# Rotary attention: slots of four equal steps, one ring of four PSUM banks, input weights split in the last expert, row work of the next batch spread over the head pairs

### Which function is being tuned?

```python
x = x + 0.5 * _L0_ffn_ref(_layernorm(x), gate_weight, wi, wo)           # 8 experts, T = 2048 rows, D = 256
x = x + _L0_attn_ref(_layernorm(x), W_attn, W_out, b_out)               # the change acts here
x = x + 0.5 * _L0_ffn_ref(_layernorm(x), gate_weight, wi, wo)
x = x + 0.5 * _L1_ffn_ref(...); x = x + _L1_attn_ref(...); x = x + 0.5 * _L1_ffn_ref(...)

def _L0_attn_ref(x, W_attn, W_out, b_out):    # x: 4 x 512 x 256, 16 query heads, 4 key heads, DK = 16, DV = 64
    qkv = x @ W_attn
    q, k, v = ...                             # split by columns, by head
    q, k = _apply_rope(q, sin, cos), _apply_rope(k, sin, cos)
    scores = einsum('bkgqd,bkld->bkgql', q, k) / DK ** 0.5
    probs = softmax(scores, axis=-1)
    ctx = einsum('bkgql,bkle->bkgqe', probs, v)
    return ctx.reshape(B, L, NH * DV) @ W_out + b_out
```

### What does the change do?

In the attention phase a slot becomes four steps, each of two comparison products (A) and the two score products (S) of one key tile, with the other items between the steps. The comparison scores run one tile further ahead, so the transposition TB of a pair stands at the end of the slot before. S, T and Y share one ring of four PSUM banks in the order of the list; Y is one row tile at a time. The split of W_attn into its high and low parts is moved into the last expert of the first phase: ScalarE makes the high part before its first Gelu of that expert, GpSimd the low part after the expert's own splits. W_out is loaded at the phase's start, and GpSimd splits it in four pieces in the first two slots. Row statistics and gathered additions of the later rows are spread over steps, and GpSimd's rotation of the next batch is put one pair earlier and between its two sums of keys.

```diff
+            if split:
+
+                sp.dma_start(wa_raw[:, :, :], W_attn.rearrange("(k p) n -> p k n", p=P)).then_inc(wa_in, 16)
...
+            if split:
+                pool.wait_ge(wa_hi, 1)
+                nc.gpsimd.tensor_tensor(wa_l[:, :, :], wa_raw[:, :, :], f32(wa_h[:, :, :]), ALU.subtract).then_inc(wa_lo, 1)
...
+                if split and isinstance(e, int) and e == E - 1:
+                    act.wait_ge(wa_in, 16)
+                    nc.scalar.activation(wa_h[:, :, :], wa_raw[:, :, :], ACT.Copy).then_inc(wa_hi, 1)
...
-    SRING = 3
+    RING = 4
...
-        def ahead(j):
-            return [("A", g + 1, j)] if g + 1 < NP else []
+        def ahead(step):
+            n = NT * (g + 1) + step + 1
+            return [("A", n // NT, n % NT)] if n < NT * NP else []
 
         def turned(c, *names):
             return [("T", c, n) for n in names] if c < n_batch else []
 
-        def rows(c, half, i):
-            return [("Y", c, half, i)] if c >= 0 else []
-
-        x0, x1 = {0: (turned(b, "K1"), []),
-                  1: (turned(b + 1, "F0"), turned(b + 1, "F1")),
-                  2: (turned(b + 1, "F2"), turned(b + 1, "F4")),
-                  3: (turned(b + 1, "F6"), turned(b + 1, "F8")),
-                  4: (rows(b - 1, 1, 0), turned(b + 1, "F3")),
-                  5: (rows(b - 1, 1, 1), turned(b + 1, "F5")),
-                  6: (turned(b + 1, "F7", "F9"), rows(b, 0, 0)),
-                  7: ([], rows(b, 0, 1))}[p]
-        late = [("V", g - 1, 1)] if g else []
-        steps = ([("H", g - 2)] if g > 1 else []) + late
-        steps += (turned(b + 1, "K0") if p == PAIRS - 1 else []) + [("T", b, f"TB{p}")] + ahead(0)
-        if p == 0:
-            steps += [("I", b + 1, 0)]
-        steps += [("S", g, 0, 0), ("S", g, 0, 1), ("S", g, 1, 0)]
-        steps += ([("U", g - 1)] if g else []) + ahead(1) + ([("R", g - 1)] if g else [])
-        if p == 0:
-            steps += [("I", b + 1, 1)]
-        steps += [("S", g, 1, 1)] + x0 + [("S", g, 2, 0)]
+        def rows(c, half, *tiles):
+            return [("Y", c, half, j) for j in tiles] if c >= 0 else []
+
+        extra = {0: (turned(b, "K1"), [], [], []),
+                 1: ([], turned(b + 1, "F0"), turned(b + 1, "F1"), turned(b + 1, "F2")),
+                 2: (turned(b + 1, "F4"), turned(b + 1, "F3"), [], turned(b + 1, "F6")),
+                 3: (turned(b + 1, "F8"), turned(b + 1, "F5"), turned(b + 1, "F7"), turned(b + 1, "F9")),
+                 4: ([], rows(b - 1, 1, 0), [], rows(b - 1, 1, 1)),
+                 5: ([], rows(b - 1, 1, 2), [], rows(b - 1, 1, 3)),
+                 6: (turned(b + 1, "K0"), rows(b, 0, 0), [], rows(b, 0, 1)),
+                 7: ([], rows(b, 0, 2), [], rows(b, 0, 3))}[p]
+
+        def rows_of(step):
+            if p == 0:
+                return [("I", b + 1, step)]
+            return [("E", 2 * (PAIRS // 2 + g - 1) + step // 2)] if g <= PAIRS // 2 and step % 2 else []
+
+        def scored(k):
+            return [("S", g, k, 0), ("S", g, k, 1)]
+
+        steps = ([("H", g - 2)] if g > 1 else []) + ([("V", g - 1, 1)] if g else []) + ahead(0) + scored(0)
+        steps += rows_of(0) + extra[0] + ([("N", b + 1)] if p == 1 else [])
+        steps += ahead(1) + scored(1) + ([("U", g - 1)] if g else []) + extra[1]
+        steps += ([("R", g - 1)] if g else []) + rows_of(1)
         c, q = (g + 2) // PAIRS, (g + 2) % PAIRS
-        steps += turned(c, f"TA{q}") + ahead(2) + [("S", g, 2, 1), ("V", g, 0)] + ahead(3)
-        if p == 0:
-            steps += [("N", b + 1)]
-        steps += ([("C", g - 1)] if g else []) + [("S", g, 3, 0), ("S", g, 3, 1)] + x1
-        return steps
+        steps += ahead(2) + rows_of(2) + scored(2) + [("V", g, 0)] + turned(c, f"TA{q}") + extra[2]
+        steps += ([("C", g - 1)] if g else []) + ahead(3) + scored(3)
+        steps += rows_of(3) + extra[3]
+        c, q = (g + 1) // PAIRS, (g + 1) % PAIRS
+        return steps + turned(c, f"TB{q}")
 
     fillers = [*range(KD), *range(KD, NF, 2), *range(KD + 1, NF, 2)]
-    prologue = [("T", 0, f"F{n}") for n in fillers] + [("T", 0, n) for n in ("K0", "TA0", "TA1")]
-    prologue += [("A", 0, j) for j in range(NT)]
+    prologue = [("T", 0, f"F{n}") for n in fillers] + [("T", 0, n) for n in ("K0", "TA0")]
+    prologue += [("A", 0, j) for j in range(NT)] + [("T", 0, "TA1"), ("A", 1, 0), ("T", 0, "TB0")]
     epilogue = [("H", NP - 2), ("V", NP - 1, 1), ("U", NP - 1), ("R", NP - 1), ("C", NP - 1), ("H", NP - 1)]
-    epilogue += [("Y", n_batch - 1, 1, i) for i in range(2)]
+    epilogue += [("Y", n_batch - 1, 1, j) for j in range(NT)]
     every = prologue + [x for g in range(NP) for x in slot(g)] + epilogue
+    in_ring = [x for x in every if x[0] in "TSY"]
...
+    def bank_of(*item):
+        return in_ring.index(item) % RING
...
+        wo_raw = [cf[:, :, :].rearrange("p i (a d) -> p (i a) d", d=D),
+                  V[:, 1].rearrange("p t h c -> p (t h c)").rearrange("p (q d) -> p q d", d=D)]
+        WO_STEPS = PAIRS // 2
...
-            return S_ps if g == 0 and j % 2 else A_ps
+            return V_ps if g == 0 and j % 2 else A_ps
...
+            def split_output_weights(i):
+
+                q, raw = slice(2 * i, 2 * i + 2), wo_raw[i // 2][:, 2 * (i % 2):2 * (i % 2) + 2, :]
+                pool.wait_ge(s["wo_hi"], 1)
+                nc.gpsimd.tensor_tensor(wo_l[:, q, :], raw, f32(wo_h[:, q, :]), ALU.subtract).then_inc(s["w_lo"], 1)
+
             deviations(0)
             for q in range(1, 4):
                 moe.gather(q)
             add_bias(0)
-            pool.wait_ge(s["wo_hi"], 1)
-            nc.gpsimd.tensor_tensor(wo_l[:, :, :], wo_raw[:, :, :], f32(wo_h[:, :, :]), ALU.subtract).then_inc(s["w_lo"], 1)
-            pool.wait_ge(s["w_lo"], 2)
 
             for g in range(NP):
                 b, p = g // PAIRS, g % PAIRS
                 if g > 1:
                     context_lo(g - 2)
+                if g < WO_STEPS // 2:
+                    split_output_weights(2 * g)
+                add_keys(g, 0)
+                if g < WO_STEPS // 2:
+                    split_output_weights(2 * g + 1)
                 if b + 1 < n_batch:
-                    if p == 2:
+                    if 2 <= p < 2 + NT:
+                        rotate(*here, b + 1, p - 2)
+                        key_columns(*here, b + 1, p - 2)
+                        query_columns(*here, b + 1, p - 2)
+                    if p == 6:
                         add_bias(b + 1)
-                    if 3 <= p < 3 + NT:
-                        rotate(*here, b + 1, p - 3)
-                        key_columns(*here, b + 1, p - 3)
-                        query_columns(*here, b + 1, p - 3)
-                add_keys(g, 0)
                 if p == 0:
                     deviations(b + 1)
                 add_keys(g, 1)
...
+            act.wait_ge(s["wo_in"], 64)
+            for A in range(2):
+                last = nc.scalar.activation(wo_h[:, A * G:(A + 1) * G, :], wo_raw[A], ACT.Copy)
+            last.then_inc(s["wo_hi"], 1)
...
-                nc.scalar.activation(PT[:, f, k, :], S_ps[:, n % SRING, :], ACT.Exp, scale=SCALE).then_inc(s["ex"], 1)
+                nc.scalar.activation(PT[:, f, k, :], ring[:, bank_of("S", g, k, f), :], ACT.Exp, scale=SCALE).then_inc(s["ex"], 1)
...
+            def tile_statistics(c, j):
+
+                if c == 1:
+                    moe.add(dve, own, NT * c + j)
+                    own.wait()
+                own.mark(nc.vector.bn_stats(stats[:, j, :], X[:, (0 if c == n_batch else NT * c) + j, :]))
+                if j == NT - 1:
+                    rows_statistics(nc, dve, own, s, X, None, stats, mv, veps, begun=True)
...
+                xs = X[:, NT * b + i, :]
+                nc.vector.tensor_tensor(xs, xs, ring[:, bank_of("Y", b, half, i), 0:D], ALU.add
...
+                if what == "N" and at[0] < n_batch:
+                    rows_normalise(nc, dve, s, X, NT * at[0], mv, rstd, xn, at[0] + 1)
...
+            def free_bank(item):
+
+                n = in_ring.index(item) - RING
+                if n < 0:
+                    return
+                what, *at = in_ring[n]
                 if what == "Y":
                     pe.wait_ge(s["res"], y_turn(*at) + 1)
+                elif what == "S":
+                    g, k, f = at
+                    pe.wait_ge(s["ex"], 8 * g + 2 * k + f + 1)
                 else:
                     pe.wait_ge(s["tev"], turn_of(*at) + 1)
                     if at[1] in ("F0", "F1"):
                         pe.wait_ge(s["xlo"], KD * at[0] + int(at[1][1:]) + 1)
 
-            def project(b, half, i):
-                pe.wait_ge(s["w_lo"], 2)
-                for j in (2 * i, 2 * i + 1):
-                    out = T_ps[:, (j % 2) * D:(j % 2 + 1) * D]
-                    for q in range(G):
-                        p = G * half + q
-                        if j % 2 == 0:
-                            pe.wait_ge(s["clo"], PAIRS * b + p + 1)
```

(88 more changed lines are left out.)

37 lines of the change are left out of this document (8 added, 29 removed).

### What does the profiler show before the change?

One profiled execution on the slowest core, in us unless ns is written; L12 is line 12 of the kernel. 1 busy time (PEld: TensorE's weight loads), 2 busy tenths in 40 slices (PEclk: granted clock), 3 DMA queues, 4 the chain that ended last, 5 costly groups with the idle time before them and its releaser, 6 DMA issues. The chain is left out here.

```text
span 1581.2 us, 23486 instructions
## 1 busy us (share of the span) xinstructions
PE 1360.9 (86%) x8248; PEld 1048.4 (66%) x8284; DVE 947.0 (60%) x1817; ACT 688.5 (44%) x1547; POOL 679.6 (43%) x583
## 2 busy tenths in 40 slices
PE   5799747998997998887588948978999999999898
PEld 5799733443443443347578946757898989899777
DVE  6445476666656656655496666746556555555465
ACT  2344323544543544441333413436555555555453
POOL 5555353764754765443634626454211111112143
PEclk9999967999998999996689977989999999999999
DMA  7444120000000000003434312012000000000101
GB/s 269 141 157 148 51 67 1 0 1 1 1 0 1 1 0 1 1 1 127 152 123 157 98 34 100 1 54 67 14 1 1 1 0 0 0 2 1 64 14 41
DMA packets 51265, 74.97 MB, mean 47 GB/s; under 512 B 4032, under 2 KB 42080, under 8 KB 51168
## 3 DMA queue, kind: packets, MB, share of 16 engines
q1 hardware_dynamic: 48096, 65.30, 12.6%
q0 software_dynamic: 3072, 8.39, 1.6%
HBM read 57.17 MB, written 16.52 MB: 47 GB/s over the span
## 5 line engine op out<-in xcount | busy, mean ns | idle before, releaser
L919 DVE TENSOR_REDUCE gqa_M<-gqa_A_ps 128x2 f32<-128x1024 f32 x126 | 153.8, 1221 | 165.8 <-PE gqa_A_ps L1069 165.4
L818 POOL TENSOR_TENSOR gqa_PS<-gqa_PT 128x512 f32<-128x512 f32 x128 | 160.7, 1277 | 187.1 <-ACT gqa_PT L877 184.2
L877 ACT ACTIVATE gqa_PT<-gqa_S_ps 128x512 f32<-128x512 f32 x256 | 141.3, 597 | 157.2 <-PE gqa_S_ps L1079 155.6
L1314 POOL TENSOR_TENSOR win_E<-win_E,win_inverse 128x512 f32<-128x512 f32 x64 | 66.7, 1042 | 302.0 <-DVE win_inverse L1437 302.0
L1352 ACT ACTIVATE win_E<-win_S_ps,win_negmax 128x128 f32<-128x128 f32 x256 | 90.7, 366 | 128.0 <-DVE win_negmax L1433 128.0
L1090 PE MATMUL gqa_V_ps<-gqa_PT,gqa_V 128*64 128x512 f32 x512 | 132.8, 642 | 14.4 <-ACT gqa_PT L877 13.9
L277 POOL TENSOR_TENSOR moe_wi_l<-moe_wi_raw,moe_wi_h 128x2048 fp32r<-128x2048 f32 x16 | 74.1, 4634 | 133.1 <-ACT moe_wi_h L308 133.1
L527 PE MATMUL moe_bank<-moe_wo_h,moe_h_h 128*128 128x256 f32 x384 | 113.4, 295 | 18.5 <-DVE moe_h_l L434 18.5
L322 ACT ACTIVATE moe_hg<-moe_bank 128x320 f32<-128x320 f32 x128 | 56.1, 438 | 147.4 <-PE moe_bank L516 143.0
L527 PE MATMUL moe_bank<-moe_wo_l,moe_h_h 128*128 128x256 f32 x384 | 111.3, 290 | 0.0
L527 PE MATMUL moe_bank<-moe_wo_h,moe_h_l 128*128 128x256 f32 x384 | 111.2, 290 | 0.0
(11 more groups left out here) (290 smaller groups left out, 3946.4 us busy)
## 6 DMA issues: line engine op xcount, KB each, us to landing
moe_wi_raw<-in_L_ffn_wi SPq DMA_DIRECT2D x16, 1024.0 KB, 5.0
moe_wo_raw<-in_L_ffn_wo SPq DMA_DIRECT2D x16, 1024.0 KB, 8.4
moe_xg<-slots SPq DMA_DIRECT2D x16, 256.0 KB, 7.6
expert_rows<-moe_ys SPq DMA_DIRECT2D x16, 256.0 KB, 2.2
slots<-moe_h_l SPq DMA_DIRECT2D x5, 512.0 KB, 9.3
all_X<-in_L_attn_x SPq DMA_DIRECT2D x4, 512.0 KB, 5.9
win_raw<-in_L_attn_Wo SPq DMA_DIRECT2D x8, 256.0 KB, 2.8
win_raw<-in_L_attn_Wq SPq DMA_DIRECT2D x6, 256.0 KB, 2.7
```

The costliest lines, as they stand in the source:

```text
L818: nc.gpsimd.tensor_tensor(PS[:, i, f, :], PT[:, f, 2 * i, :], PT[:, f, 2 * i + 1, :], ALU.add).then_inc(s["add"], 1)
L877: nc.scalar.activation(PT[:, f, k, :], S_ps[:, n % SRING, :], ACT.Exp, scale=SCALE).then_inc(s["ex"], 1)
L919: nc.vector.tensor_reduce(M[:, j, p, :], first_scores(g, j)[:, 0:2, 0:L], AX.X, ALU.max).then_inc(s["mx"], 1)
```

### What were the times without the change?

| | |
|---|---|
| time, median of 3 runs | 1578.81 us (1577.17 to 1582.18) |
| the profiled execution's own time, and its span | 1582.93 us, 1581.2 us |
| busy: PE, PEld, DVE, ACT, POOL | 1360.9, 1048.4, 947.0, 688.5, 679.6 us |
| mean granted TensorE clock | 0.934 |
| last expert's last product ends, attention's first instructions start | 186.6 us, 190.6 us |
| attention's first row maximum and last row maximum start (L919) | 231.4 us, 694.3 us |
| PE in the stretch 420 to 460 us | 37.65 of 40 us |
| VectorE's row maxima (L919) | 128 in all, 1221 ns each |
| ScalarE's copy of `qB` (L869) | 32 in all, 598 ns each |
| all marked waits of PE from 231 to 712 us | 57.2 us |

### Did it help?

New time over old: 0.9842, so faster.

The kernel after took 1555.56 us (median, 1549.64 to 1559.77) against 1580.49 us before: ratio 0.9842, 95% interval 0.9816 to 0.9868, so 25 us faster.

What follows compares the result with a forecast made beforehand. TensorE was taken as the limit in the loop over 32 head pairs. Terms: -20 (products in twos) + 10 (waits) - 4 (head) + 1 (last expert) - 4 (first slots) = -17 us; likeliest 1562 us, range 1544 to 1581.

Steps and rivals of the forecast that it cites:

- The pairing of the score products: Attention loop: eight score products per pair in four groups of two remove about 0.64 us a pair, 20 us in all.
- The price of a lone product: Attention loop: a score product issued alone holds TensorE's queue some 0.33 us.
- The waits: Attention loop: new TensorE waits, some 65 us, replace old waits and unmarked gaps put at 55 us: 10 us worse.
- the wait of 11.2 us for `qB`: Attention loop: scores wait 11.2 us for the copy of qB; with TB a step ahead, most of it goes.
- The head: Before the attention loop: a shorter addition gives 2 us and a shorter prologue 2 us, 4 us gained.
- The addition beside GpSimd's weight split: At the head: this addition, 2.60 us beside the split against 0.47 us alone, gets shorter, gaining 2 us.
- the shorter prologue: At the head: the shorter prologue brings 2 us.
- The last expert: Last expert of the first phase: gives back about 1 us.
- The first slots: First slots of the attention loop: smaller steps of later rows save some 4 us.
- The way to a slower time: Attention loop: maxima stretched by GpSimd's row work hold every comparison step 1 us longer: 32 more, 1594 us; slower 0.14.

### Why the total came out near the forecast, though several of its steps did not

The prediction said 1562 us (1544 to 1581), 17 us faster; measured 1555.56 us, 25 us faster. It added 20 us gained by issuing the score products in twos, 10 us lost to new waits, 4 us gained at the head, 1 us lost in the last expert and 4 us gained in the first slots. That the total came near is partly luck: the pairing net of its waits (10 us) and the head (4 us) gave nothing in the stretches they were counted in, and a gain that the sum did not have, at the batch boundaries (the first two of the eight slots of batches 2, 3 and 4), took their place. The slots here run from one of ScalarE's context copies to the next; the loop runs from the first row maximum to the last of these copies.

**What made the kernel faster.** The gain needs two parts of the change: the ring of four PSUM banks shared by scores, transpositions and projections, and the transposition of the second query block (TB) at the end of the slot before. With a single bank for transpositions and projections the new kernel was 2.3% or 36 us slower (1.0069 of the kernel before, against 0.9842); with TB back at its slot's start 1.85% or 29 us slower (1.0024). Either undoes the whole gain. With the score products ungrouped it stayed at 0.9832, and with VectorE's row work lumped (statistics of the next batch two tiles at a time, the normalisation ahead of the context scaling) at 0.9845, both equal to 0.9842 within their intervals of some 0.25%. In the profiled executions the attention loop went from 484.5 to 458.7 us: 19.8 us of the 25.7 us came off the six boundary slots (100.1 to 80.3 us), 5.7 us off the stretch before the first copy, and 0.3 us off the other 25 slots together. At the boundaries TensorE's idle time fell by 2.1 us only (18.4 to 16.3 us). The larger part is that none of it is at half clock any more: of its work there 19.9 us ran at 1.2 GHz before and none after, worth 10 us at most (half of 19.9, an estimate). Over the whole loop the time at half clock went from 48.8 to 18.4 us.

It is not shown that the ring and the early TB alone make the boundaries short. With the single bank the boundary slots of the new kernel took 88.8 us and with the late TB 91.6 us, not 100.1 us, and more was lost in the other slots (23.4 and 15.5 us).

**The pairing of the score products (20 us): right in work, wrong in time.** Two products in different row halves take 0.40 us together, as one does alone. TensorE's busy time on scores fell by 22 us, from 75.4 to 53.4 us; 16.6 us of that is the pairing (70.0 us with it undone in the new kernel), the rest came with the other parts of the change, among them the shorter time at half clock. But an ordinary slot stayed at 15.1 us, from 15.3, with TensorE's busy time 12.70 us instead of 14.43 us. Undone in the new kernel the pairing was worth nothing; alone in the old kernel it gave 11 us, 6.8 us of them in the loop. The Trainium skill, in "TensorE: Matmul & The Clock Gate", "Part 3: Packing small matmuls", says that products in different row groups of the array run at the same time. The trace agrees (0.40 us for one and for two); the time of the kernel shows that this pays only as far as nothing else waits. The price of a lone product, some 0.33 us of the queue, holds (420.58 to 420.91 us in the profile before), but the 0.34 us given as its evidence is the hold of a pair of comparison products.

**The waits (a net loss of 10): the sum hit, its place missed.** Each kind was about as forecast: 29.4 us for the maxima (29 forecast), 17.9 us for the newest `qA` (19) and 12.6 us for the key sums (16), 59.9 us in place of 64. TensorE's idle time in the loop grew from 60.1 to 69.7 us, 9.6 us. But that is 14.5 us more in the 25 ordinary slots and 4.9 us less at the boundaries and before the first copy. In the ordinary slots the waits cancelled the pairing fully (-0.3 us over all of them), not by half.

**The missing term: the batch boundary and the clock.** The prediction named the wait of 11.2 us for `qB`, but counted it among waits that are traded one for another, and had no term for the clock. The longest of these waits was 2.5 us, at the end of a chain: normalisation of the next rows on VectorE (2.40 us), late context scaling, late context copy on ScalarE, and the copy of `qB` behind it. A second wait of 2.0 us followed, by its timing for the single bank that the transposed rows of the next batch held, and the slot that began with the late copy had 10.2 us at half clock. Moving only VectorE's row work in the old kernel cut the first of the two slots from 17.7 to 13.5 us and left the second at 18.5 us, where the single bank stood; it made the old kernel 12 us faster, 5.2 us of them in the loop. In the new kernel, where TB is early, lumping the row work again left the first slot at 12.4 us, from 12.1. So the first wait had two cures, the row work moved away or TB moved ahead. Of the 8.7 us that the middle boundary (36.6 to 27.9 us) lost, 1.9 us are idle time of TensorE (7.6 to 5.7 us) and up to 4.9 us the clock (half of the 9.7 us of work at 1.2 GHz, an estimate); the rest is work, of which the pairing is a part.

**The head (4 us gained): both parts came, and were lost again.** The first row maximum came 0.4 us later. The addition beside GpSimd's weight split did go from 2.60 to 0.48 us, and the shorter prologue did bring 2 us (3.5 us from the transposition of the first keys to the first maximum, from 5.5). But loading W_out at the phase's start, which the prediction left out of its sum, made the second addition wait 2.32 us for its gathered expert rows, so that the first normalisation began 1.3 us later than before; and a VectorE subtraction beside the first piece of GpSimd's split of W_out took 1.86 us instead of 0.64. With the load, and with it the split, issued later, the first maximum came at 226.2 us, 5.6 us earlier: 4.4 us by the rows and 1.2 us by the subtraction. The Trainium skill, in "DMA: Bandwidth & Descriptors", "Issuing engines are not separate DMA queues", says that transfers of all issuing engines share 16 DMA engines and interleave. This run agrees in so far as a load issued by SyncE delayed gathers issued by GpSimd.

**The last expert (1 us lost)** lost nothing: its last product started at 186.15 us in the profile after and at 186.28 us before. **The first slots (4 us gained)** gained 5.7 us, but mostly not by the smaller steps of the later rows that the prediction named: with the row work lumped again in the new kernel the stretch took 38.7 us, from 37.0, so these give 1.7 us. TensorE was idle 2.9 us less there (11.5 to 8.6) and did 5.3 us less of its work at half clock. **The phase's end**, not in the sum, gained 3.6 us (13.0 to 9.4); with the old order it was 10.5 us in two other runs, so most of this may be spread. The later phases, unchanged, took 5.8 us more in the profiled execution; in all ten profiled executions they took 846 to 858 us, so this is within their own spread.

**The way to a slower time** (maxima stretched, every comparison step 1 us longer) did not come: the mean of a row maximum was 1216 ns, from 1221 ns. Its price was also mis-summed: with four comparison steps in each of 32 pairs, 1 us a step is 128 us; the 32 us of the prediction are 1 us a pair.

**What stays open.** The ring alone and the early TB alone were not tried in the kernel before. The new order asks more of a bank than the old one (it is slower than the kernel before on a single bank), so the 36 us that the ring is worth to it are not what the ring would bring to the old order. GpSimd's earlier rotation of the next batch, the projection by single row tiles and the earlier split of W_attn were not undone by themselves. Why the late TB alone costs 29 us is explained only in part: TensorE's idle time in the loop does not grow (69.3 us, from 69.7), its busy time grows by 26.4 us, and 26.6 us more of its work run at half clock, which makes 13 us of it (half, an estimate).

### What carries over to other kernels?

Measure a loop slot by slot before pricing a change of order: where one busy engine's work shrinks and the slot doesn't, waits have taken it up. Here the gain lay in the few slots that were longer than their neighbours. There, follow the wait back through every queue (a copy that is ready may stand behind a late one, a bank may be held by a reader that is busy elsewhere), and count the slower clock that follows a stall. When a load is moved to a place where others are in flight, put its transfer into the sum.

### What did the runs show of the hardware that was not expected?

Time at half clock went with long boundary slots. In the four profiled executions whose six boundary slots took 80.3 to 82.0 us together, the loop had 18.4 to 26.2 us at 1.2 GHz; in the six where they took 88.8 to 100.1 us, it had 37.9 to 48.8 us. In the kernel before, TensorE stood still for 2.5 us (493.2 to 495.7 us), the granted clock was 0.5 from 495.2 us, and eight products took 3.68 us instead of 1.94 us. VectorE's addition of 256 columns took 2.60 us beside a GpSimd subtraction and 0.48 us without it, and its subtraction of 64 columns (`kst`) 1.86 us beside GpSimd's bias addition and W_out split, 0.64 us beside the bias addition alone and 0.23 us beside neither.
